# Batch 1's heads begin 16 slots behind batch 0's instead of 20, in both head-wise attentions

## The chip, the cores and the metric

One Trainium2 chip, all 8 of its cores. Each core runs the same program on 2 of the 16 batches. The time is device time in microseconds (us) of the slowest core; less is better. The engines of a core are PE (TensorE: matmuls and transposes; its weight loads are listed as PEld), DVE (VectorE), ACT (ScalarE), POOL (GpSimd) and SP (SyncE, which issues the transfers). They run their own instruction streams in order and wait for each other on semaphores.

## What is computed

Four residual layers one after the other, on x (16 batches, 256 tokens, 512 features) with a context of the same shape, all in float32:

- L0: 16-head cross attention, head size 32; queries of x, keys and values of the layer-normed context; softmax over the masked keys; output projection, added to x times tanh(gate).
- L1: one wide attention (one head of 512), added times alpha.
- L2: an RWKV block: a time mix with a recurrent scan, then a channel mix.
- L3: layer norm, 16-head cross attention with biases and mask, added to x; then layer norm, 512 to 2048, GELU, 2048 to 512, added to x.

The two head-wise attentions of L0 and L3 are what the change touches. Cut to what matters:

```
q, k, v = (split into 16 heads of 32)
attn = softmax(q @ k.T * scale + mask)
out = attn @ v
x = x + factor * (merge heads(out) @ Wo)
```

## The kernel before, in words

`attention(ph, first, start, ahead)` (line 368) is called as "A" for L0 and "E" for L3. A core has B = 2 batches of T = 256 tokens; H = 16. Matrix products in full precision are made of three: each operand is split into a high part, rounded by an ACT copy, and a low part, which DVE or POOL subtracts (in the trace names with hi and lo).

The order of the work is written out by hand in turns and slots. There are four turns (c = 0 to 3, `TURNS`), each of 20 slots (`SLOTS` = H + 4); each engine's program walks the same turns and slots and issues what it has in each. What a batch b does in turn c:

- `front` in turn b: projections to Q, K and V (lines 568, 722, 839). In slots 13 to 16 PE makes the two halves of V; DVE evicts them in slots 15 and 17; the last parts of Q and K are evicted in slots 11 to 14.
- heads in turn b + 1: slot s begins head s. PE makes the scores of two heads in every second slot (`scores`, line 468); DVE adds the mask and takes the minimum (`softmax`, line 783, custom operation at L792); ACT does the exponential (`exp`, line 659, at L666). LAG = 2 slots later PE transposes the head's probabilities (`transpose_p`, line 487, at L499) into the one PSUM bank `tb`, and DVE (even heads, L802) or ACT (odd heads, L676) copies them out. After every four heads PE multiplies them with V (`values`, line 512, at L524). So a batch's heads take slots 0 to 19, and in slots 16 to 19 they drain: only the last transposes, the spread of the reciprocals of the sums (`reciprocal` on DVE, line 905; `spread_sums` on PE through `tb`, L509; `copy_spread` on ACT, L683) and the last values are left.
- `out_part` in turn b + 2: DVE normalises oT (L920), ACT and DVE split it (L750, L890; slots 1 to 3), PE projects it with Wo in slots 4 to 7 in four halves, DVE adds the result to X in slots 7 and 9 (L899 in A, L903 in E).

From turn 2 on, `ahead` runs work of the next layer, at a position that counts on from slot 0 of turn 2: 20 x (c - 2) + s. In A it is `Fold`: the 1 MB weights of L1, which SP fetches as soon as batch 1's V is made, are split at 3, 5, 7 and 9 (ACT high, POOL low at L266), and eight products of 12 matmuls, 128x512 each, are made at 8 to 15 and evicted one slot later (L1784, L1790). In E it is `MlpFront` (line 1793): weights are split at `HIGH_AT`, batch 0's rows get their statistics at `STATS_AT` (DVE, then the root on POOL, L297 and L299), are normalised at `APPLY_AT` (L305), transposed at `XPOSE_AT` and the slot behind it (L208; ACT L1845, L1851; DVE L1855), and the eight parts of the up projection (24 matmuls each, L173) begin at `UP_AT`.

A turn's slots are no barrier: an engine goes on as soon as its waits allow. Each phase (A, B, C, D, E, F) ends in a barrier of all engines.

Of the kernel before, what the change touches and what calls it, by code (L numbers as in the profile page):

```python
# [85 lines left out]
def program(nc, d):  # L86
# [4 lines left out]
    with top:  # L91
# [276 lines left out]
        def attention(ph, first, start, ahead):  # L368
# [3 lines left out]
            with ctx:  # L372
# [44 lines left out]
                TURNS, SLOTS = range(B + 2), H + 4  # L417
                SPLIT_AT = {1: 2, 9: 3}
# [48 lines left out]
                def pe_program():  # L467
# [166 lines left out]
                    for c in TURNS:  # L634
                        for s in range(SLOTS):
                            heads = 0 <= c - 1 < B
                            if heads and s - LAG in (SPREAD_AT, H):
                                spread_sums(c - 1, (s - LAG) // H)
                            if heads and s < H and s % HP == 0:
                                scores(c - 1, s // HP)  # L640
                            if heads and LAG <= s < H + LAG:
                                transpose_p(c - 1, s - LAG)
                            if first and c == 0:
                                if s == 0:
                                    opening()
                            elif 0 <= c < B:
                                front(c, s)
                            if c >= 2:
                                out_part(c - 2, s)
                            if heads and s >= HG + LAG and (s - HG - LAG) % HG == 0:  # L650
                                values(c - 1, (s - HG - LAG) // HG)
                            if c >= B:
                                ahead.pe(s + SLOTS * (c - B))

                def act_program():
# [96 lines left out]
                    for c in TURNS:  # L752
                        for s in range(SLOTS):
                            heads = 0 <= c - 1 < B
                            if heads and s - LAG in (SPREAD_AT, H):
                                copy_spread(c - 1, (s - LAG) // H)
# [3 lines left out]
                            if heads and s < H:  # L760
                                exp(c - 1, s)
                            if heads and LAG <= s < H + LAG and (s - LAG) % 2:
                                copy_pT(c - 1, s - LAG)
# [12 lines left out]
                            if c >= B:  # L776
                                ahead.act(s + SLOTS * (c - B))

                def dve_program():
# [105 lines left out]
                    def out_part(o, s):  # L885
# [6 lines left out]
                        elif s in (7, 9):  # L892
# [29 lines left out]
                    for c in TURNS:  # L922
                        for s in range(SLOTS):
                            heads = 0 <= c - 1 < B
                            if heads and s < H:
                                softmax(c - 1, s)
                            if heads and LAG <= s < H + LAG and (s - LAG) % 2 == 0:
                                copy_pT(c - 1, s - LAG)
# [17 lines left out]
                            if c >= B:  # L946
                                ahead.dve(s + SLOTS * (c - B))

                def pool_program():
                    if not first:  # L950
                        POOL.wait_ge(*rows_in(2))
                    for c in TURNS:
                        for s in range(SLOTS):
# [6 lines left out]
                            if c >= B:  # L960
                                ahead.pool(s + SLOTS * (c - B))
# [831 lines left out]
        class MlpFront:  # L1793
# [3 lines left out]
            HIGH_AT = {4: 0, 7: 1, 10: 2, 13: 3, 17: 4}  # L1797
            STATS_AT, APPLY_AT, XPOSE_AT, UP_AT, NU = 9, 10, 11, 14, NI // 2
# [874 lines left out]
```

## Time and profile before

| | us |
|---|---|
| median of the runs | 674.37 (2 runs, 672.29 to 676.46) |
| the profiled execution | 674.27 |
| its span on the slowest core (core 5) | 672.5 |
| spans of the eight cores | 666.1 to 672.5 |
| PE busy in the span | 570.4 (85%) |
| DVE / ACT / POOL busy | 383.0 (57%) / 262.2 (39%) / 153.3 (23%) |

The profile is that of one execution on its slowest core; its times count from that core's first instruction. A row of windows gives, for a stretch, its length, each engine's busy time (with the count of instructions in brackets), then PEclk, the TensorE clock that was granted, as a share of 2.4 GHz, and the transfers. A row of the timeline gives the start, the length (for merged instructions from the first's start to the last's end), the engine, the line, what is written <- what is read, the shape, the count, and in square brackets how long the engine was idle before it and for whose result it waited. Matmuls are pipelined: the start of the next one lies ahead of the end of the one before, so that a cost is better read from start to start. Line numbers are those of the kernel before.

### The profile page before, as it was taken

To read this page: it belongs to the slowest core of one execution; us is meant where nothing else is said; L and a number is where in the kernel's file an instruction comes from. 1 tells how busy PE (TensorE), PEld (TensorE's weight loads), DVE (VectorE), ACT (ScalarE), POOL (GpSimd) and SP (SyncE) were. 2 spreads that over 40 slices of the span, in tenths; PEclk is the share of its full clock that TensorE was granted. 3 is DMA by queue.
4 is the path that set the end of the run, shared out by engine and by line. 5 is a ranking of instruction groups with operands and counts; after the bars stand their busy time and mean duration, and the time that the engine had idled before them with its cause. 6 is when DMAs were issued, how large, how long until landed. Compare 5 with 4: busy or idle time off the path is not lost. (4 is left out here: it accounts for less than half of the span.)

```text
span 672.5 us, 9071 instructions; the slowest of 8 cores (666.1 to 672.5 us)
## 1 busy us (share of the span) xinstructions
PE 570.4 (85%) x3417; PEld 439.4 (65%) x3417; DVE 383.0 (57%) x768; ACT 262.2 (39%) x611; POOL 153.3 (23%) x92
## 2 busy tenths in 40 slices
PE   2888979968978996999964389988989778988997
PEld 2876757747956783667631174647767657967996
DVE  3666555433356369989997864745665563146211
ACT  2737486423220221041341031324484774457320
POOL 1000045002000114766664500001000252421000
PEclk9889979989976897698955769997999787989999
DMA  7700170006600254444578406211001900040000
GB/s 232 213 1 1 22 230 0 1 2 160 207 0 2 73 126 117 125 125 99 129 176 216 133 0 199 83 28 39 1 1 33 330 15 1 1 140 1 33 1 31
DMA packets 31227, 56.02 MB, mean 83 GB/s; under 512 B 5888, under 2 KB 10608, under 8 KB 31184
## 3 DMA queue, kind: packets, MB, share of 16 engines
q1 hardware_dynamic: 30032, 54.40, 28.6%
q10 hardware_dynamic: 1152, 1.05, 0.6%
q8 instruction: 27, 0.44, 0.3%
q14 instruction: 16, 0.13, 0.1%
HBM read 53.35 MB, written 2.10 MB: 82 GB/s over the span
## 5 line engine op out<-in xcount | busy, mean ns | idle before, releaser
L1110 POOL TENSOR_TENSOR weights_raw<-C_S,C_rT 128x1024 f32<-128x1024 f32 x31 | 66.3, 2140 | 54.0 <-DVE C_K L1581 52.7
L266 POOL TENSOR_TENSOR weights_lo<-weights_raw,weights_lo 128x2048 fp32r<-128x2048 f32 x6 | 27.5, 4577 | 127.3 <-ACT weights_lo L260 127.3
L1165 PE MATMUL vbank<-C_mix,weights_raw 128*128 128x256 f32 x192 | 47.9, 408 | 0.0
L173 PE MATMUL bank<-E_sides_lo,weights_lo 128*128 128x256 f32 x312 | 42.5, 295 | 3.1 <-PEq L277 1.9
L1165 PEld LDWEIGHTS vbank<-C_mix,weights_raw 128*128 128x128 f32 x192 | 38.8, 206 | 8.9 <-issue 3.0
L666 ACT ACTIVATE A_late_raw<-A_late_raw,A_smin 128x256 f32<-128x256 f32 x64 | 32.0, 502 | 30.5 <-DVE A_smin L792 30.3
L173 PEld LDWEIGHTS bank<-E_sides_lo,weights_lo 128*128 128x128 f32 x312 | 40.2, 201 | 5.3 <-issue 3.9
L1571 DVE TENSOR_TENSOR weights_raw<-weights_raw,vbank 128x1024 f32<-128x1024 f32 x32 | 38.9, 1215 | 7.0 <-DMA weights_raw<-act_vT 6.6
L1272 PE MATMUL bank<-weights_raw,C_gather 128*32 128x256 f32 x256 | 24.3, 467 | 19.9 <-POOL weights_raw L1110 10.7
L666 ACT ACTIVATE E_late_raw<-E_late_raw,E_smin 128x256 f32<-128x256 f32 x64 | 32.0, 502 | 20.5 <-DVE E_smin L792 20.4
L792 DVE CUSTOM_DVE_ANT_0 A_late_raw<-vbank,A_late_raw 128x256 f32<-128x256 f32 x64 | 24.3, 419 | 27.3 <-PE vbank L483 27.3
L1591 DVE TENSOR_TENSOR_SCAN C_S<-bank,C_K 128x512 f32<-128x512 f32 x32 | 38.9, 1216 | 0.5 <-ACT bank L1353 0.5
L792 DVE CUSTOM_DVE_ANT_0 E_late_raw<-vbank,E_late_raw 128x256 f32<-128x256 f32 x64 | 24.3, 419 | 22.2 <-PE vbank L483 22.2
L2503 DVE TENSOR_TENSOR F_hp_lo<-F_h,F_hp_hi 128x512 fp32r<-128x512 f32 x16 | 11.9, 753 | 34.2 <-ACT F_hp_hi L2489 34.2
L499 PE MATMUL bank<-ident,E_late_raw 128*128 128x128 f32 x128 | 22.5, 304 | 10.4 <-DVE E_late_raw L802 4.5
L1272 PEld LDWEIGHTS bank<-weights_raw,C_gather 128*32 128x32 f32 x256 | 6.4, 120 | 32.4 <-issue 17.8
L499 PE MATMUL bank<-ident,A_late_raw 128*128 128x128 f32 x128 | 21.1, 290 | 7.0 <-DVE A_late_raw L802 3.5
L173 PE MATMUL bank<-A_sides_lo,weights_lo 128*128 128x256 f32 (+1 forms) x132 | 24.8, 342 | 1.8 <-DVE A_V L868 1.8
L499 PEld LDWEIGHTS bank<-ident,E_late_raw 128*128 128x128 f32 x128 | 15.4, 153 | 16.7 <-ACT E_late_raw L666 8.8
L1581 DVE TENSOR_TENSOR C_K<-weights_raw 128x508 f32<-128x508 f32 x32 | 25.1, 784 | 0.0
L499 PEld LDWEIGHTS bank<-ident,A_late_raw 128*128 128x128 f32 x128 | 14.8, 145 | 12.9 <-ACT A_late_raw L666 6.1
L1507 DVE SCALAR_TENSOR_TENSOR C_mix<-vbank,vectors,C_sx 128x256 f32<-128x256 f32 x32 | 13.4, 479 | 17.0 <-PE vbank L1177 17.0
(365 smaller groups left out, 1387.8 us busy)
## 6 DMA issues: line engine op xcount, KB each, us to landing
weights_raw<-act_vT SPq DMA_DIRECT2D x32, 512.0 KB
weights_raw<-in_L_xattn_fc_w SPq DMA_DIRECT2D x3, 1024.0 KB, 10.3
E_late_raw<-in_L_xattn_proj_w SPq DMA_DIRECT2D x2, 1024.0 KB, 9.3
Z_raw<-in_xT SPq DMA_DIRECT2D x2, 512.0 KB, 12.2
A_raw<-in_ctx SPq DMA_DIRECT2D x2, 512.0 KB, 9.1
A_late_raw<-in_L_WqT SPq DMA_DIRECT2D x4, 256.0 KB, 8.7
A_late_raw<-in_L_WkT SPq DMA_DIRECT2D x2, 512.0 KB, 10.5
A_late_raw<-in_L_WvT SPq DMA_DIRECT2D x2, 512.0 KB, 12.5
```

The lines of the kernel that those rows point to most:

```text
L173: ins = PE.matmul(out, lhs[x], rhs[y], start=first and i == 0 and j == 0, stop=last and i == n - 1 and j == 2)
L266: POOL.tensor_tensor(self.pairs[i][1], self.raws[i], self.pairs[i][0].bitcast(F32), ALU.subtract).then_inc(*self.lo.inc())
L499: ins = PE.transpose(tb[:, kt * T + t * P:kt * T + (t + 1) * P], sm[h % NS][:, t, kt * P:(kt + 1) * P], ident[:, :])
L666: ins = ACTE.activation(sm[h % NS][:, t, :], sm[h % NS][:, t, :], ACT.Exp, scale=-1.0, bias=smin_t[:, t, h:h + 1], accum_out=ssum[:, t, h: ...
L792: DVE.tensor_tensor_reduce(out=sm[h % NS][:, t, :], in0=sb[h % NS][:, t * T:(t + 1) * T], in1=mb[b % 2][:, :], scale=1.0, scalar=FMAX, op0 ...
L1110: engine.tensor_tensor(Vk[N % NV][:, :, :].rearrange("p j (t e) -> p j t e", e=2), Sx[N % NX][:, :, :, None].broadcast_to([P, JQ, TP, 2]), ...
L1165: ins = PE.matmul(bank[:, c * T:(c + 1) * T], w[:, k, m * P:(m + 1) * P], xT[:, k, :], start=k == 0, stop=k == KC - 1)
L1272: ins = PE.matmul(YB[32 * j:32 * (j + 1), G % 2 * T:(G % 2 + 1) * T], gather[:, q, :], Vk[N % NV][:, j, :], start=q == 0, stop=q == QN - 1)
L1507: ins = DVE.scalar_tensor_tensor(mf[i % 3][:, m, :], bank[c2][:, c * T:(c + 1) * T], stack[:, KC * f + m:KC * f + m + 1], sx[:, m, :], ALU ...
L1571: DVE.tensor_tensor(Vk[N % NV][:, :, :], Vk[N % NV][:, :, :], kb[g // 2][:, None, g % 2 * T:(g % 2 + 1) * T].broadcast_to([P, JQ, T]), ALU ...
L1581: DVE.tensor_tensor(Kp[N % NX][:, :, 1:TP], v[:, :, 0:T - 2:2], v[:, :, 1:T - 2:2], ALU.add).then_inc(*paired_dve.inc())
L1591: DVE.tensor_tensor_scan(Sx[N % NX][:, :, :].rearrange("p j t -> p (j t)"), WB[:, :], Kp[N % NX][:, :, :].rearrange("p j t -> p (j t)"), 0 ...
```

## The change

Turn 2 has 16 slots instead of 20. A batch's heads are found by a position that counts through all slots, and batch 1's begin 16 slots behind batch 0's: its heads 0 to 3 run in slots 16 to 19 of turn 1, and heads 4 to 15 in slots 0 to 11 of turn 2; its drain is in slots 12 to 15 of turn 2. In a slot that has a part of each batch, batch 0's comes first in each kind of step (spread, scores, transposes and so on). Turn 3 keeps 20 slots, and the positions of `ahead` go on from 16 there instead of 20. Exp waits for a reciprocal at heads 0 and 8 of batch 1 instead of at head 0 alone, as the sums of both batches lie in one tile. DVE's additions to X move from slots 7 and 9 to 6 and 8. In `MlpFront` statistics, apply and transposes come one position earlier, up parts two, two splits of weights one.

```diff
@@ -415,6 +415,20 @@
                 SPREAD_AT = 10
 
                 TURNS, SLOTS = range(B + 2), H + 4
+
+                def slots(c):
+
+                    return range(SLOTS if c < 2 or c == B + 1 else H)
+
+                def past_turn_1(c, s):
+
+                    return H * (c - 2) + s
+
+                def own_slots(c, s):
+
+                    at = SLOTS * c + s if c < 2 else 2 * SLOTS + H * (c - 2) + s
+                    return [(b, at - SLOTS - H * b) for b in range(B) if 0 <= at - SLOTS - H * b < SLOTS]
+
                 SPLIT_AT = {1: 2, 9: 3}
 
                 ld_msk = sig.two(f"{ph}_ld_msk")
...
@@ -632,14 +646,16 @@
                             proj_N(fb[t], wo, oTp, t, 2, 2, first=False).then_inc(*om.inc())
 
                     for c in TURNS:
-                        for s in range(SLOTS):
-                            heads = 0 <= c - 1 < B
-                            if heads and s - LAG in (SPREAD_AT, H):
-                                spread_sums(c - 1, (s - LAG) // H)
-                            if heads and s < H and s % HP == 0:
-                                scores(c - 1, s // HP)
-                            if heads and LAG <= s < H + LAG:
-                                transpose_p(c - 1, s - LAG)
+                        for s in slots(c):
+                            for b, n in own_slots(c, s):
+                                if n - LAG in (SPREAD_AT, H):
+                                    spread_sums(b, (n - LAG) // H)
+                            for b, n in own_slots(c, s):
+                                if n < H and n % HP == 0:
+                                    scores(b, n // HP)
+                            for b, n in own_slots(c, s):
+                                if LAG <= n < H + LAG:
+                                    transpose_p(b, n - LAG)
                             if first and c == 0:
                                 if s == 0:
                                     opening()
@@ -647,10 +663,11 @@
                                 front(c, s)
                             if c >= 2:
                                 out_part(c - 2, s)
-                            if heads and s >= HG + LAG and (s - HG - LAG) % HG == 0:
-                                values(c - 1, (s - HG - LAG) // HG)
+                            for b, n in own_slots(c, s):
+                                if n >= HG + LAG and (n - HG - LAG) % HG == 0:
+                                    values(b, (n - HG - LAG) // HG)
                             if c >= B:
-                                ahead.pe(s + SLOTS * (c - B))
+                                ahead.pe(past_turn_1(c, s))
 
                 def act_program():
                     if not first:
...
@@ -659,8 +676,8 @@
                     def exp(b, h):
 
                         g = b * H + h
-                        if h == 0 and b:
-                            ACTE.wait_ge(*rsum(2 * b))
+                        if h % HALF == 0 and b:
+                            ACTE.wait_ge(*rsum(2 * b - 1 + h // HALF))
                         for t in range(NT):
                             ACTE.wait_ge(*smin(2 * g + t + 1))
                             ins = ACTE.activation(sm[h % NS][:, t, :], sm[h % NS][:, t, :], ACT.Exp, scale=-1.0,
...
@@ -889,7 +908,7 @@
                             DVE.wait_ge(*hi_t(2 * o + c2 + 1))
                             DVE.tensor_tensor(chunk2(oTp[1], c2), chunk2(oT, c2), chunk2(oTp[0], c2).bitcast(F32),
                                               ALU.subtract).then_inc(*lo_t.inc())
-                        elif s in (7, 9):
+                        elif s in (6, 8):
                             t = s // 2 - 3
                             DVE.wait_ge(*om(2 * o + t + 1))
                             if first:
@@ -920,16 +939,18 @@
                         DVE.tensor_tensor(chunk2(oT, c2), as2(ob), chunk2(oT, c2), ALU.mult).then_inc(*normed.inc())
 
                     for c in TURNS:
-                        for s in range(SLOTS):
-                            heads = 0 <= c - 1 < B
-                            if heads and s < H:
-                                softmax(c - 1, s)
-                            if heads and LAG <= s < H + LAG and (s - LAG) % 2 == 0:
-                                copy_pT(c - 1, s - LAG)
-                            if heads and s in (HALF + 2, H + 1):
-                                reciprocal(c - 1, s // H)
-                            if heads and s == SPREAD_AT + LAG + 1:
-                                normalize(c - 1, 0)
+                        for s in slots(c):
+                            for b, n in own_slots(c, s):
+                                if n < H:
+                                    softmax(b, n)
+                            for b, n in own_slots(c, s):
+                                if LAG <= n < H + LAG and (n - LAG) % 2 == 0:
+                                    copy_pT(b, n - LAG)
+                            for b, n in own_slots(c, s):
+                                if n in (HALF + 2, H + 1):
+                                    reciprocal(b, n // H)
+                                if n == SPREAD_AT + LAG + 1:
+                                    normalize(b, 0)
                             if c >= 2 and s == 0:
                                 normalize(c - 2, 1)
                             if first and c == 0:
...
@@ -1794,8 +1815,8 @@
 
 
 
-            HIGH_AT = {4: 0, 7: 1, 10: 2, 13: 3, 17: 4}
-            STATS_AT, APPLY_AT, XPOSE_AT, UP_AT, NU = 9, 10, 11, 14, NI // 2
+            HIGH_AT = {4: 0, 7: 1, 9: 2, 12: 3, 17: 4}
+            STATS_AT, APPLY_AT, XPOSE_AT, UP_AT, NU = 8, 9, 10, 12, NI // 2
             LAST_BEFORE_OUT, GELU_AT = NU - 2, H + 8
 
             def __init__(self, ctx, split):
```

The loops of ACT and POOL, and DVE's call of `ahead`, are changed in the same manner as those shown.

## Rows read from the trace of the kernel before

**Rows 1.** Windows of the slowest core, parts of attentions A and E

```profile
core 5: us, PE busy (x) PEld busy (x) DVE busy (x) ACT busy (x) POOL busy (x), PEclk, DMA share, GB/s
77.81:82.58 4.77, 3.99 (x36) 2.72 (x35) 1.97 (x4) 1.20 (x2) 0.00 (x0) 1.00 0.09 20
82.58:90.08 7.50, 3.71 (x49) 2.86 (x45) 6.11 (x24) 5.82 (x20) 0.00 (x0) 0.88 1.00 277
90.08:96.20 6.12, 6.12 (x20) 4.84 (x21) 1.38 (x5) 5.21 (x11) 4.39 (x1) 0.59 0.96 311
96.20:134.59 38.39, 38.39 (x261) 29.53 (x261) 19.26 (x57) 22.12 (x56) 14.01 (x4) 1.00 0.02 5
134.59:141.37 6.78, 2.85 (x29) 1.61 (x28) 3.86 (x7) 2.94 (x5) 0.00 (x0) 1.00 0.01 2
141.37:149.52 8.15, 7.36 (x24) 5.57 (x24) 1.50 (x2) 0.00 (x0) 0.00 (x0) 0.79 0.00 0
514.81:527.07 12.26, 7.75 (x80) 5.64 (x78) 8.08 (x28) 7.02 (x22) 0.00 (x0) 0.92 0.64 188
539.90:549.15 9.25, 5.07 (x50) 3.31 (x49) 7.67 (x27) 7.42 (x21) 7.01 (x4) 1.00 0.00 1
549.15:561.40 12.25, 10.11 (x60) 6.98 (x60) 7.38 (x21) 9.11 (x22) 4.04 (x2) 0.50 0.01 1
```

**Rows 2.** Windows, middle of batch 0's heads in A, same columns

```profile
48.00:60.00 12.00, 9.49 (x95) 7.13 (x93) 8.45 (x30) 10.35 (x34) 0.00 (x0) 1.00 0.00 1
```

**Rows 3.** Chain that ended last, in order of time: start, us, what

```profile
594.95 8.24 DMA E_late_raw<-in_L_xattn_proj_w
```

**Rows 4.** Timeline of PE, end of turn 1 and start of turn 2, A

```profile
79.64 0.60 PE L499 MATMUL bank<-ident,A_late_raw 128*128 128x128 f32 x4
81.02 0.63 PE L509 MATMUL bank<-ident,A_late_raw 128*128 128x128 f32 x4 [0.78 <-ACT A_late_raw L676]
...
82.58 0.39 PE L483 MATMUL vbank<-A_K_hi,A_Q_hi 32*128 32x256 f32 x2
...
85.27 0.66 PE L499 MATMUL bank<-ident,A_late_raw 128*128 128x128 f32 x4 [1.36 <-ACT A_late_raw L666]
...
90.08 1.09 PE L499 MATMUL bank<-ident,A_late_raw 128*128 128x128 f32 x4 [1.26 <-ACT A_late_raw L676]
```

**Rows 5.** Timeline of PE in the dense part of A

```profile
100.50 1.62 PE L173 MATMUL bank<-weights_lo,A_late_lo 128*128 128x512 f32 x6
102.06 0.39 PE L483 MATMUL vbank<-A_K_hi,A_Q_hi 32*128 32x256 f32 x2
...
102.96 0.66 PE L499 MATMUL bank<-ident,A_late_raw 128*128 128x128 f32 x4
103.37 3.00 PE L173 MATMUL bank<-weights_lo 128*128 128x512 f32 x12
106.22 0.60 PE L499 MATMUL bank<-ident,A_late_raw 128*128 128x128 f32 x4
...
111.01 1.07 PE L524 MATMUL bank<-A_late_raw,A_V 128*32 128x256 f32 x16
```

**Rows 6.** Groups by line, A, 77.8 to 149.5: copies, shapes, busy us, mean ns

```profile
L666 ACT ACTIVATE A_late_raw<-A_late_raw,A_smin 128x256 f32<-128x256 f32 x32 | 16.0, 500 | 12.9 <-DVE A_smin L792 12.8
...
L802 DVE COPY A_late_raw<-bank 128x512 f32<-128x512 f32 x9 | 6.2, 688 | 4.8 <-PE bank L499 4.8
...
L676 ACT ACTIVATE A_late_raw<-bank 128x512 f32<-128x512 f32 x9 | 5.3, 590 | 7.7 <-PE bank L499 7.7
```

**Rows 7.** Timeline of POOL and DVE on the way to E's up projections

```profile
540.19 4.56 POOL L266 TENSOR_TENSOR weights_lo<-weights_raw,weights_lo 128x2048 fp32r<-128x2048 f32 x1 [5.82 <-ACT weights_lo L260]
...
545.02 0.71 POOL L299 TENSOR_TENSOR F_rstd<-F_rstd,mhalf 128x2 f32<-128x2 f32 x1
...
547.59 4.53 POOL L266 TENSOR_TENSOR weights_lo<-weights_raw,weights_lo 128x2048 fp32r<-128x2048 f32 x1 [1.86 <-ACT weights_lo L260]
...
550.61 2.06 DVE L1855 TENSOR_TENSOR E_sides_lo<-E_sides_raw,E_sides_lo 128x512 fp32r<-128x512 f32 x1 [2.87 <-ACT E_sides_lo L1851]
```

More of the change, by code:

```diff
@@ L752, in act_program @@
                     for c in TURNS:
[L753 to L756 removed]
+                        for s in slots(c):
+                            for b, n in own_slots(c, s):
+                                if n - LAG in (SPREAD_AT, H):
+                                    copy_spread(b, (n - LAG) // H)
                             if first and c == 1 and s == 4:
@@ L759, in act_program @@
                                 ACTE.activation(tg[:, :], gate[:, :], ACT.Tanh).then_inc(*ready.inc())
-                            if heads and s < H:
-                                exp(c - 1, s)
-                            if heads and LAG <= s < H + LAG and (s - LAG) % 2:
-                                copy_pT(c - 1, s - LAG)
+                            for b, n in own_slots(c, s):
+                                if n < H:
+                                    exp(b, n)
+                            for b, n in own_slots(c, s):
+                                if LAG <= n < H + LAG and (n - LAG) % 2:
+                                    copy_pT(b, n - LAG)
                             if first and c == 0:
@@ L776, in act_program @@
                             if c >= B:
-                                ahead.act(s + SLOTS * (c - B))
+                                ahead.act(past_turn_1(c, s))
                 def dve_program():
@@ L922, in dve_program @@
                     for c in TURNS:
-                        for s in range(SLOTS):
-                            heads = 0 <= c - 1 < B
-                            if heads and s < H:
-                                softmax(c - 1, s)
-                            if heads and LAG <= s < H + LAG and (s - LAG) % 2 == 0:
-                                copy_pT(c - 1, s - LAG)
-                            if heads and s in (HALF + 2, H + 1):
-                                reciprocal(c - 1, s // H)
-                            if heads and s == SPREAD_AT + LAG + 1:
-                                normalize(c - 1, 0)
+                        for s in slots(c):
+                            for b, n in own_slots(c, s):
+                                if n < H:
+                                    softmax(b, n)
+                            for b, n in own_slots(c, s):
+                                if LAG <= n < H + LAG and (n - LAG) % 2 == 0:
+                                    copy_pT(b, n - LAG)
+                            for b, n in own_slots(c, s):
+                                if n in (HALF + 2, H + 1):
+                                    reciprocal(b, n // H)
+                                if n == SPREAD_AT + LAG + 1:
+                                    normalize(b, 0)
                             if c >= 2 and s == 0:
@@ L946, in dve_program @@
                             if c >= B:
-                                ahead.dve(s + SLOTS * (c - B))
+                                ahead.dve(past_turn_1(c, s))
                 def pool_program():
@@ L952, in pool_program @@
                     for c in TURNS:
-                        for s in range(SLOTS):
+                        for s in slots(c):
                             if c >= 2 and not first and s in (2, 4):
@@ L960, in pool_program @@
                             if c >= B:
-                                ahead.pool(s + SLOTS * (c - B))
+                                ahead.pool(past_turn_1(c, s))
                 sp_program()
```

## The prediction

> **What bounds the kernel now.** I read the windows view first, cut at the starts of the instructions that open each part of the two head-wise attentions, called A (first layer) and E (last layer) [rows 1]. A dense part is one where PE is busy for its whole length at clock 1.00, as 96.20 to 134.59. A sparse part is one where PE waits: 82.58 to 90.08, where it is busy for 3.71 of 7.50 us, 134.59 to 141.37 (2.85 of 6.78), and in E 539.90 to 549.15 (5.07 of 9.25). Behind each the granted clock falls: 0.59 in 90.08 to 96.20, 0.79 in 141.37 to 149.52, 0.50 in 549.15 to 561.40, where 0.50 is 1.2 of 2.4 GHz. The second view, the same windows over the middle of batch 0's heads in A, shows PE busy for 9.49 of 12 us, with the clock at 1.00 throughout [rows 2]. Last, the chain that ended last begins right behind E, with a transfer whose issue follows the barrier [rows 3]: every phase ends in a barrier, so what A and E save shifts all that follows as a block.
>
> The change removes no instruction. It can only fill the sparse parts and spare the slow clock behind them. In A, from the first instruction of slot 16 of turn 1 (77.81) to the last (149.52), 71.7 us, the dense part excepted, I count: 0.8 us idle before 82.58, 3.8 us before 90.08, 2.2 us of slow clock before 96.20, 4.3 us idle before 141.37 and 1.6 us of slow clock behind it: 12.7 us that could go in A.
>
> **What the chain of one head costs.** PE, DVE and ACT take turns on the single transpose bank tb: PE transposes a head, DVE or ACT copies it out, PE may transpose the next. The barest instance is the transpose of head 15 at 79.64 and the next use of tb at 81.02, with one ACT copy between: 1.38 us [rows 4]. Batch 1's heads 0 to 2 begin their transposes at 85.27 and, two slots on, 90.08: 2.4 us a slot, and each waits for ACT [rows 4]. ACT has 1.0 us of exp per head (two of 500 ns) and a copy of 0.6 for every second one, DVE the other copies, 0.69 [rows 6]. PE's own share is small. From starts in the dense part [rows 5]: scores of two heads 0.90 (102.06 to 102.96), one head's transposes 0.41 (to 103.37), one fold product 2.85 (to 106.22), half an output projection 1.56 (100.50 to 102.06), values of four heads 1.07. A head is 0.45 + 0.41 + 0.27 = 1.1 us of PE, so with no filler the chain, not PE, sets a slot.
>
> **The change in A, part by part.** (1) Slot 16 of turn 1 has a V projection of 1.56; head 0's and 1's scores go in front of it (0.90). The last Q and K parts of batch 1 are evicted at slots 12 and 14, so these scores don't wait. Batch 0's head 15 is then transposed at 77.81 + 0.90 + 0.41 + 1.56 = 80.7 instead of 79.64: one us of drain paid. (2) Slots 17 to 19 hold almost nothing now; heads 1 to 3 run there. Batch 0's last ACT copy is now queued behind an exp, and PE's spread, values and next scores behind that copy. (3) Turn 2's slots 0 to 3 have no filler before or after; now heads 4 to 7 run there. So seven slots in a row, from head 15's transposes to those of batch 1's head 6, go at the chain's pace. Its cost can't be read off: the ends are 1.38 (bare) and 2.4 us a slot (measured with the same operations, including the normalisation and its splits, which fall in two of the seven). I take 2.2, nearer to 2.4, as five of the seven lack those extras but all have both batches' or two heads' exps in ACT's order: head 6 at 80.7 + 7 x 2.2 = 96.1. Before it is at 102.96 (slot 8). (4) What is left then: before, from 102.96 to 149.52, 46.56 us. After, four output halves more (6.24), as they now lie behind head 6 instead of ahead of it. (5) The last four fold products now lie beside batch 1's drain. Before, the last product was followed by two transposes, spread and values (0.82 + 0.6 + 1.07 = 2.5 us) in 6.78, 4.3 us idle; after, those are ahead of it, and behind it come its own eviction on ACT, then two splits of oT on ACT and DVE in turn (five operations of 0.6 to 0.7): 3.1 us. That gives 1.2. (6) With so short a gap the last projections stay at full clock: 8.15 becomes 4 x 1.56 less overlap plus 0.75, about 6.6: 1.6. Sum: 96.1 + 46.56 + 6.24 - 1.2 - 1.6 = 146.1 against 149.52. **A gives 3.4 us**, if the clock holds in the seven slots. Bounds by the pace: at 2.4 it gives 2.0, at 1.4 it gives 9.
>
> The added wait of exp for head 8 on batch 0's second reciprocal is nothing: that reciprocal runs in slot 17, seven slots earlier. The moved SP issues are not moved in time (they wait for the V projections, 1 us later); the X additions, one slot earlier, free the fold's banks before product 0. POOL's splits of the L1 weights are behind ACT at slots 3, 5, 7, 9 as before, 4.6 us each; they now have 4 slots fewer of heads ahead, yet start no earlier than slot 3, so two of them end about when product 0 wants them (within 0.5 us).
>
> **The change in E.** The same start: slot 16's transposes start at 514.81, 437.0 us behind those of A at 77.81 [rows 1], so head 6 comes at 96.1 + 437.0 = 533.1, and slot 4 with it, instead of at about 527.07 (where the slow clock of the outputs begins, as 90.08 in A), 6.0 later. Slots 4 and 5 then lack the slow clock (2.2), so slot 7 is 3.8 us later than before. There the way to the MLP begins: POOL's second split, then the reciprocal root behind it on POOL's queue (ends 544.75 and 545.73 [rows 7]), apply, turn, scale, split, and the first up projection at 561.40. After: the root ends at 549.5. From it to the first up part are now slots 9 to 12 instead of 10 to 14; before they took 15.7 us, 3.1 a slot, at half clock. Four slots at 3.1 are 12.4; without the two heads' softmax that the last of them lacks I take 11.9: first up part at 561.4, as before. It can lie between 9.5 (only the links themselves) and 15.7. Behind it all is dense until 594.5, minus the two heads' transposes (0.82) that are now ahead. **E gives 0.8 us**, between -3 and +4. GELU, the kept copies and the last output projection keep their order, and PE is full there, so the four slots taken out of the turn cost and give nothing.
>
> **Sum.** 3.4 + 0.8 = 4.2. The profiled execution took 674.27 us (span 672.5) and the median of the two runs is 674.37, so there is nothing to correct: 670.2.
>
> **The rivals.** (a) The clock falls in the seven slots all the same. Their PE work is 13 pieces, 8.6 us plus some 0.2 of drain each for eight that stand alone: 10.2 of 15.4 us, 66%, between the 79% of rows 2, which held it, and the 49% and 55% of rows 1, which did not. Then slots 4 and 5 cost their 2.2 us again, in A and in E: 670.2 + 4.4 = 674.6. The Trainium skill ("TensorE: Matmul & The Clock Gate", section "A second HAM failure mode: psum-queue depth-cycling") says that frequent short idles between groups of matmuls are enough to re-throttle, with no long stall: that speaks for (a); the trace agrees for 539.90 to 549.15, whose idles are about 1 us each, and not for rows 2.
>
> (b) Slower: the two batches hinder each other in the chain. ACT does an exp ahead of each old copy, DVE a softmax ahead of each old copy and reciprocal, and under a fallen clock every transposition is longer (1.09 at 90.08 against 0.66). At 2.8 us a slot instead of 2.2, over 14 slots, that is 8.4, with the clock's 4.4: 683.0. It decides from a pace of 2.5 on (14 x 0.3 = 4.2, the whole gain). For it: each handoff in rows 4 waits for ACT. Against it: rows 2, where heads and fillers together run with PE at 79%.
>
> (c) Faster: the interleaving hides latencies, since two independent chains share the slots; pace 1.8 gives 14 x 0.4 = 5.6: 664.6. For it: before, 3.8 us idle with only one chain. Against: one tb bank.
>
> (d) POOL gets in the way in E. DVE's split of oT-sized operands, 128x512 with two SBUF inputs, took 2.06 us while POOL's 4.53 us split ran from 547.59 to 552.12 and ended 0.55 behind it [rows 7]. With the split one slot earlier and apply one slot earlier, a whole 4.6 can fall on the way to the up part: 674.8. The Trainium skill ("SBUF — State Buffer", section "🔬 SBUF: two separate sides") calls the port pair of DVE and GpSimd an exclusive lock for the whole instruction, which by its wording would block DVE until POOL is done; the trace agrees in that row.
>
> **How the numbers follow.** Forecast 0.36, (a) 0.27, (b) 0.13, (c) 0.13, (d) 0.09, the rest 0.02. The range from 663 to 679 takes in the forecast, (a), (d), (c) and the lighter half of (b), and the 2 us either way by which the two runs of before differ from their median. Two per cent, about what a measurement of this kernel tells from no change, is 13.5 us: the whole 12.7 us of A would have to go and some of E's too, or the pace to rise above 3. Faster 0.03, same 0.94, slower 0.03.
>
> **What would show it.** Right: head 6 of batch 1 transposed 15 us behind batch 0's head 15, clock 1.00 in turn 2's slots 4 and 5, about 3 us between last fold product and last output projection, that at 1.00; A's span 3.4 us shorter; root in E 3.8 us later, first up part at nearly the same place. Wrong: a PEclk of 0.5 to 0.6 around 90 or 527 (a), an idle DVE split beside a POOL split (d), or A's dense part starting past 98 (b) or ahead of 94 (c).

## The result, and the profile after

The median went from 676.40 us (10 runs) to 682.79 us (11 runs, 678.43 to 685.51). Three of the ten runs of before (689.96 to 733.16), and some cores of the profiles of e7, e8 and e11 in B, C or F, were in a slower state with a lower granted clock: such runs are in no ratio, and of those three profiles only A and E are read. The ratio is 1.0111, 95% interval 1.0081 to 1.0141, or about 7.5 us. That is less than 2%, but clear of the noise. The forecast was 670.2 with a range of 663 to 679, so it had the wrong sign, and the time lies outside the range. The profiled execution took 684.14 us, with a span of 682.4 on core 2.

The slowest of eight cores scatters, so I also cut each core's span at the issue of the transfers that open B, C, D, E and F and took the mean of the eight cores.

| mean of 8 cores, us | to B's start (A) | B | C | D | E | F | span |
|---|---|---|---|---|---|---|---|
| before | 148.2 | 52.1 | 202.4 | 44.1 | 144.4 | 77.7 | 668.9 |
| after | 151.7 | 52.1 | 203.5 | 44.1 | 147.75 | 77.95 | 677.15 |

A lost 3.5 where 3.4 was to be gained, and E lost 3.4 where 0.8 was to be gained. C moved by 1.1, but it has the same code in both and lies between 200.3 and 203.5 in the other profiles that can be read there, so nothing is read from it. A and E repeat within 0.8 us where their code is the same, but for one pair named below.

The windows of the slowest core after, in the columns of [rows 1], for A and then E:

```profile
77.00:84.00 7.00, 5.89 (x49) 4.54 (x48) 3.48 (x13) 3.31 (x11) 0.00 (x0) 1.00 0.17 35
84.00:90.00 6.00, 5.02 (x40) 2.94 (x39) 3.42 (x15) 3.88 (x13) 0.00 (x0) 0.72 0.93 294
90.00:96.00 6.00, 4.60 (x52) 3.14 (x52) 4.71 (x19) 4.77 (x16) 0.00 (x0) 1.00 1.01 323
96.00:102.00 6.00, 5.46 (x38) 4.46 (x39) 2.47 (x12) 6.00 (x12) 3.72 (x1) 1.00 0.13 49
102.00:106.00 4.00, 4.00 (x32) 2.56 (x30) 3.97 (x5) 1.43 (x5) 4.00 (x2) 1.00 0.00 0
106.00:110.00 4.00, 0.22 (x1) 0.00 (x0) 3.04 (x6) 1.27 (x5) 1.42 (x1) 0.78 0.00 0
110.00:114.00 4.00, 3.55 (x21) 3.03 (x22) 0.78 (x4) 2.96 (x4) 1.82 (x1) 0.50 0.01 2
114.00:118.00 4.00, 4.00 (x11) 3.12 (x11) 2.64 (x7) 1.81 (x8) 2.74 (x1) 0.50 0.02 4
...
557.00:575.00 18.00, 11.23 (x61) 9.05 (x62) 6.73 (x19) 10.73 (x22) 9.53 (x4) 0.59 0.00 1
```

The slow stretch of 90.08 to 96.20 [rows 1] is gone: on this core the clock is 1.00 from 90 to 106, turn 2's slots 4 and 5 included, as forecast. It had fallen before that, in 84 to 90, where batch 1's first heads run beside batch 0's drain. But a new hole stands at 106 to 110, in which PE does 0.22 us of work, and behind it the clock is 0.50 for 8 us. The timeline of PE, as in [rows 4], shows the pace of the heads and then the hole:

```profile
80.50 0.60 PE L513 MATMUL bank<-ident,A_late_raw 128*128 128x128 f32 x4
...
83.67 0.66 PE L513 MATMUL bank<-ident,A_late_raw 128*128 128x128 f32 x4
...
96.54 0.63 PE L513 MATMUL bank<-ident,A_late_raw 128*128 128x128 f32 x4 [0.93 <-ACT A_late_raw L693]
...
104.60 1.62 PE L173 MATMUL bank<-weights_lo,A_late_lo 128*128 128x512 f32 x6
110.45 1.09 PE L523 MATMUL bank<-ident,A_late_raw 128*128 128x128 f32 x4 [4.23 <-ACT A_late_raw L693]
...
113.81 5.15 PE L173 MATMUL bank<-weights_lo 128*128 128x512 f32 x12
```

Batch 0's head 15 is transposed at 80.50, batch 1's head 0 at 83.67 and its head 6 at 96.54. From head 15 to head 6 this core takes 16.0 us, five others 15.3, and the mean of the eight is 15.6. The clock over that stretch is 0.89 on seven cores. On core 4 it is 0.80, and there it is still 0.68 in the 6 us behind head 6.

The 4.23 us of idle time before 110.45 is put down to ACT, but ACT had itself been idle for 5.30 us before its exp at 108.73, for DVE's softmax. So the reader looks at DVE and POOL in the same stretch, in their timelines:

```profile
98.28 9.14 POOL L266 TENSOR_TENSOR weights_lo<-weights_raw,weights_lo 128x2048 fp32r<-128x2048 f32 x2 [65.18 <-ACT weights_lo L260]
```

```profile
102.03 0.69 DVE L821 COPY A_late_raw<-bank 128x512 f32<-128x512 f32 x1
102.63 0.24 DVE L928 RECIPROCAL A_rsum<-A_ssum 128x16 f32<-128x16 f32 x1
102.91 4.79 DVE L932 COPY A_late_raw<-A_rsum 128x512 f32<-128x512 f32 x1
107.62 0.74 DVE L918 SCALAR_TENSOR_TENSOR X<-bank,tanh_gate,X 128x512 f32<-128x512 f32 x1
108.28 0.41 DVE L811 CUSTOM_DVE_ANT_0 A_late_raw<-vbank,A_late_raw 128x256 f32<-128x256 f32 x1
```

The copy at L932 spreads batch 1's first reciprocals over 512 columns, so that PE can transpose them. It took 4.79 us and ended at 107.70, 0.28 behind the second of POOL's two splits, which ran without a gap from 98.28 to 107.42. Half of that block is 4.57, so the second split began at about 102.85, and the copy became ready just behind that. The same copy took 2.10 before, also until 0.28 behind a split of POOL, and 0.43 in E, where no split ran beside it. These are POOL and then DVE before:

```profile
109.33 4.60 POOL L266 TENSOR_TENSOR A_sides_lo<-A_sides_raw,A_sides_lo 128x2048 fp32r<-128x2048 f32 x1 [1.45 <-ACT A_sides_lo L260]
```

```profile
112.11 2.10 DVE L913 COPY A_late_raw<-A_rsum 128x512 f32<-128x512 f32 x1
...
545.72 0.43 DVE L913 COPY E_late_raw<-E_rsum 128x512 f32<-128x512 f32 x1
```

All eight cores agree: 2.09 to 2.12 before; after, 4.74 to 4.80 on seven cores. It was 3.48 on core 4, where the second split began later (101.86) and the copy became ready 1.40 into it (103.26). In E after, POOL and then DVE, where [rows 7] has those of before:

```profile
543.05 4.60 POOL L266 TENSOR_TENSOR weights_lo<-weights_raw,weights_lo 128x2048 fp32r<-128x2048 f32 x1 [65.55 <-ACT weights_lo L260]
...
557.19 0.71 POOL L299 TENSOR_TENSOR F_rstd<-F_rstd,mhalf 128x2 f32<-128x2 f32 x1
560.26 4.52 POOL L266 TENSOR_TENSOR weights_lo<-weights_raw,weights_lo 128x2048 fp32r<-128x2048 f32 x1 [2.37 <-ACT weights_lo L260]
```

```profile
546.52 1.42 DVE L932 COPY E_late_raw<-E_rsum 128x512 f32<-128x512 f32 x1
...
564.24 1.09 DVE L1876 TENSOR_TENSOR E_sides_lo<-E_sides_raw,E_sides_lo 128x512 fp32r<-128x512 f32 x1 [3.89 <-ACT E_sides_lo L1872]
```

Here too the copy, now 1.42 (1.78 or 1.79 on six other cores), ends 0.29 behind a split, and the split of the normed rows ends 0.55 behind another one. The first up part starts at 569.63, 48.3 us behind slot 16's first scores (521.35), and takes 5.49 us; before the two were 46.6 and 3.72. As means of the eight cores, E's 3.4 us are 2.3 from E's start to the first up part (111.2 before, 113.5 after) and 1.1 from there to F's start, by the slower clock.

E has a third such meeting, near its end. The fifth split of the MLP's weights now lies beside DVE's last split of oT, which takes 4.68 us on all eight cores instead of 0.69. POOL and then DVE:

```profile
591.61 4.61 POOL L266 TENSOR_TENSOR E_QK_lo<-E_QK_raw,E_QK_lo 128x2048 fp32r<-128x2048 f32 x1 [16.26 <-ACT E_QK_lo L260]
```

```profile
592.09 4.68 DVE L909 TENSOR_TENSOR E_late_lo<-E_late_raw,E_late_lo 128x512 fp32r<-128x512 f32 x1 [3.99 <-ACT E_late_lo L767]
```

PE was still busy with up parts until the output projection began at 597.51, without an idle between them, so this one cost nothing.

### The profile page after: what moved, and what is told of

Read it like the earlier page. It is cut to its first block and busy times, and to the rows that moved or that the text cites. A ratio compares the mean times of both kernels' runs of the same rounds, so it can differ in the third digit from the quotient of the medians.

```text
span 682.4 us, 9073 instructions; the slowest of 8 cores (671.6 to 682.4 us)
## 1 busy us (share of the span) xinstructions
PE 571.8 (84%) x3417; PEld 440.5 (65%) x3417; DVE 389.8 (57%) x768; ACT 262.1 (38%) x611; POOL 153.5 (22%) x92
## 5 line engine op out<-in xcount | busy, mean ns | idle before, releaser
L1131 POOL TENSOR_TENSOR weights_raw<-C_S,C_rT 128x1024 f32<-128x1024 f32 x31 | 66.4, 2142 | 54.9 <-DVE C_K L1602 52.8
L173 PE MATMUL bank<-E_sides_lo,weights_lo 128*128 128x256 f32 x312 | 45.3, 309 | 4.2 <-PEq L277 1.9
L173 PEld LDWEIGHTS bank<-E_sides_lo,weights_lo 128*128 128x128 f32 x312 | 43.3, 216 | 6.0 <-issue 3.1
L2524 DVE TENSOR_TENSOR F_hp_lo<-F_h,F_hp_hi 128x512 fp32r<-128x512 f32 x16 | 11.9, 755 | 34.2 <-ACT F_hp_hi L2510 34.2
L173 PEld LDWEIGHTS bank<-A_sides_lo,weights_lo 128*128 128x128 f32 x132 | 20.6, 206 | 4.8 <-issue 3.1
```

The lines of the kernel that those rows point to most:

```text
L173: ins = PE.matmul(out, lhs[x], rhs[y], start=first and i == 0 and j == 0, stop=last and i == n - 1 and j == 2)
L1131: engine.tensor_tensor(Vk[N % NV][:, :, :].rearrange("p j (t e) -> p j t e", e=2), Sx[N % NX][:, :, :, None].broadcast_to([P, JQ, TP, 2]), ...
```

## The experiments

My theory after the result: PE's hole in A is the spread copy, held until the split ends that POOL is running; in E the same copy and DVE's split of the normed rows are held for shorter times. The rivals: the interleaving itself costs, because two batches share ACT, DVE and one transpose bank; or the clock falls from the interleaving. Ratios are against the kernel before on the same chip, A and E are the mean stretches as in the table.

**e1 and e2: the two attentions one at a time.** A lead of 16 slots in only one of them, and the other with 20 and the MLP's old slots:

```
LEAD = H if first else SLOTS        # e1; e2: H if not first
... LEAD * (c - 2) + s ...          # in place of H * (c - 2) + s
```

> Only A has its batches 16 slots apart; E and its MLP positions are as before. In the two profiles A takes 3.1 us longer (mean of the eight cores, 113.4 to 116.5 us from its first scores to the start of the next phase) and E 2.7 us longer (120.0 to 122.7). If the two losses are separate, this kernel has the first alone: about 3 us above before in all, A near 116.5, E near 120. If A's loss upsets the phases behind it (the clock, or transfers), the total is nearer to the 7 us of the whole change.

> Only E has its batches 16 slots apart. Separate losses: A near 113.4, E near 122.7, some 2.7 us above before in all. Together with the other run the two should add up to the whole change, about 7.5 us.

e1: 1.0059 (1.0032 to 1.0086), A 151.7, E 144.8. e2: 1.0062 (1.0029 to 1.0096), A 147.7, E 147.5. Each attention loses by itself, as much as in the changed kernel, and the two losses add up: 0.59% and 0.62% against 1.11%. Neither is a knock-on of the other.

**e3: the copy away from POOL's path.** The first spread copy of each batch goes to ACT; nothing else is changed.

```
-DVE.tensor_copy(spread, rsum_t[:, :, 0:HALF, None].broadcast_to(...)).then_inc(*spread_out.inc())
+ACTE.activation(spread, rsum_t[:, :, 0:HALF, None].broadcast_to(...), ACT.Copy).then_inc(*spread_act.inc())
```

> The changed kernel, but the first of the two copies that spread the reciprocals of a batch (head sums 0 to 7) is made by ACT instead of DVE, in both attentions. Port theory: DVE's copy took 4.79 us in A instead of 0.43, as it was held up by a POOL split of 4.6 us that began just before it, and softmax, exp and PE behind it stood still (PE 4.2 us idle, then clock 0.50 for 8 us, which doubled the first product, 5.15 for 2.98 us). Then this run takes A from 116.5 to about 109 us, E by 1 or 2 us, and the total falls below before. Rival, the seven slots at the chain's pace hinder each other: then the copy's place changes little, A stays at 114 or more, and the added 0.6 us of ACT in slot 10 even costs.

1.0032 (0.9982 to 1.0082); A 145.7, E 145.7. The two attentions answer as the theory asks, but the whole did not fall below before, as I had expected. On core 5 the timelines of POOL, of ACT and of PE show the copy at 0.63 us inside POOL's second split (101.91 to 106.53), and product 0 at its usual 2.99:

```profile
101.91 4.62 POOL L266 TENSOR_TENSOR weights_lo<-weights_raw,weights_lo 128x2048 fp32r<-128x2048 f32 x1 [1.28 <-ACT weights_lo L260]
```

```profile
103.30 0.63 ACT L701 ACTIVATE A_late_raw<-A_rsum 128x512 f32<-128x512 f32 x1
```

```profile
106.48 0.60 PE L524 MATMUL bank<-ident,A_late_raw 128*128 128x128 f32 x4
108.33 0.63 PE L514 MATMUL bank<-ident,A_late_raw 128*128 128x128 f32 x4 [0.34 <-ACT A_late_raw L709]
108.71 2.99 PE L173 MATMUL bank<-weights_lo 128*128 128x512 f32 x12
```

The hole is gone, and A is 6.0 shorter than in the changed kernel, 2.5 shorter than before. This can be split at the start of fold product 0 (mean of eight cores). From there to B's start it is 46.3 us before, 40.3 after and 39.4 in e3; product 0 starts at 101.9, 111.4 and 106.3. So 5.1 of the 6.0 us are the hole and what waits for it, and 0.9 is the slow clock in and behind product 0.

**e5: the same edit on the kernel before**, as a control.

> The kernel before, with the first spread copy of each batch on ACT, as in the run on the changed kernel where A fell from 151.7 to 145.7 us (mean of the eight cores, start of the run to the start of the second phase). Port theory: before, the copy met POOL once, in A, for 2.10 us instead of 0.43, inside the dense part where PE had products to do; so nothing is gained, A stays at 148.2 and E at 144.4, within 0.5 us each, and the total at 1.00. If instead the edit is good by itself, whatever the distance of the batches, A falls here by several us too, and what the run on the changed kernel showed says little about the change.

1.0029 (0.9985 to 1.0073); A 147.5, E 145.1 (before 148.2 and 144.4), which is the scatter of repeats. Moving the copy to ACT brings at most 0.7 in A by itself, so e3's gain of 6.0 comes from the collision that it removes.

**e4: the splits moved instead of the copy.** The copy stays on DVE, the second split of the fold's weights comes one slot later, and so do the third and the fourth:

```
-HIGH_AT = {3: 0, 5: 1, 7: 2, 9: 3}
+HIGH_AT = {3: 0, 6: 1, 8: 2, 10: 3}
```

> The changed kernel, with the four splits of L1's weights in A at positions 3, 6, 8 and 10 instead of 3, 5, 7 and 9, so that POOL's first split is not followed at once by its second. Port theory: the copy, ready at about 102.9 us, finds POOL free and takes 0.43 us; no stall of 4 us, clock at 1.00 there; but the second split ends some 2 to 3 us later, on which the first product waits: A at 111 to 114 us. Rival (pace of the seven slots): A only gets later, 117 or more, as the products wait for their weights.

1.0018 (0.9990 to 1.0046); A 147.3, E 147.3. POOL, DVE and PE on core 5:

```profile
97.05 4.61 POOL L266 TENSOR_TENSOR weights_lo<-weights_raw,weights_lo 128x2048 fp32r<-128x2048 f32 x1 [64.75 <-ACT weights_lo L260]
103.77 4.56 POOL L266 TENSOR_TENSOR weights_lo<-weights_raw,weights_lo 128x2048 fp32r<-128x2048 f32 x1 [2.11 <-ACT weights_lo L260]
```

```profile
101.90 0.43 DVE L932 COPY A_late_raw<-A_rsum 128x512 f32<-128x512 f32 x1
```

```profile
108.39 4.61 PE L173 MATMUL bank<-weights_lo 128*128 128x512 f32 x12 [0.97 <-POOL weights_lo L266]
```

The same instruction on the same engine took 0.43 us, because it fell between two splits (101.66 to 103.77). That is the sharpest evidence for the theory. The delay of the second split then costs something of its own: product 0 waits 0.97 for it (0.95 to 0.97 on all cores), and A gains less than in e3. On this core product 0 took 4.61 us, at a clock of 0.57 in 108 to 112; on six others it took 3.0 to 3.1.

**e6 and e9: the collision put into the kernel before.** If the copy that waits for POOL is the cause, a longer wait must do harm without any change of the heads. e6 had HIGH_AT 3, 5, 9, 10 and e9 3, 5, 8, 9.

> The kernel before (20 slots), with A's splits at positions 3, 5, 9 and 10 instead of 3, 5, 7 and 9, so that POOL's third and fourth split of 4.6 us follow each other and the spread copy of slot 10 is caught by them. Port theory: the copy takes 4 to 9 us instead of 2.10 and PE runs dry behind it: A rises from 148.2 by 3 us or more, at an unchanged distance of the batches. Rival (the distance of 16 slots is what costs): the copy may be long, but A stays within 1 us of 148.2.

> The kernel before, with the third split of the fold's weights one slot later, so that GpSimd has the third and fourth splits back to back around the moment at which VectorE spreads batch 1's reciprocals in A. Theory (the copy is held by GpSimd's split, and GpSimd's next queued split takes the operands again before the copy can): GpSimd runs about 107.5 to 112.1 and 112.1 to 116.7, the copy, ready at about 112, takes 4.5 to 4.8 us instead of 2.1, and A (to the start of B) grows from 148.2 by 1 to 3 us; less than the 3.5 of the changed kernel, since the copy lies in the dense part here, where PE has a fold product to do meanwhile. Rival (the long copy comes from batch 0's drain beside batch 1's heads, by whatever else the new order brings): the copy stays at 2.1 us or below and A at 148.2 within 0.5.

e6 missed its aim, and its two runs give no ratio. The copy took 2.10 to 2.13 as before, and A was 147.9. But its profile answers another question. POOL and DVE on core 2:

```profile
108.76 4.62 POOL L266 TENSOR_TENSOR weights_lo<-weights_raw,weights_lo 128x2048 fp32r<-128x2048 f32 x1 [7.91 <-ACT weights_lo L260]
113.41 4.74 POOL L266 TENSOR_TENSOR A_sides_lo<-A_sides_raw,A_sides_lo 128x2048 fp32r<-128x2048 f32 x1
```

```profile
111.54 2.12 DVE L913 COPY A_late_raw<-A_rsum 128x512 f32<-128x512 f32 x1
```

Here the next split followed 0.03 us behind the first while the copy was waiting (its high part from ACT was there 0.05 before the first ended). The copy still ended 0.28 behind the first (113.66 against 113.38), and the second took 4.74 instead of 4.60. So the waiting copy got in between the two. The idea in the expectation of e9, that the queued split takes the operands again before the copy can, is borne out by no run, and e6 speaks against it; in every long copy here what counts is how early in one split it became ready.

e9 hit its aim: 1.0043 (1.0015 to 1.0072), A 150.4, E 144.45. POOL and DVE on its core 5:

```profile
104.25 4.62 POOL L266 TENSOR_TENSOR weights_lo<-weights_raw,weights_lo 128x2048 fp32r<-128x2048 f32 x1 [4.83 <-ACT weights_lo L260]
108.82 4.59 POOL L266 TENSOR_TENSOR A_sides_lo<-A_sides_raw,A_sides_lo 128x2048 fp32r<-128x2048 f32 x1
```

```profile
109.84 0.24 DVE L909 RECIPROCAL A_rsum<-A_ssum 128x16 f32<-128x16 f32 x1
110.12 3.57 DVE L913 COPY A_late_raw<-A_rsum 128x512 f32<-128x512 f32 x1
```

The copy, ready 1.30 us into the second split, took 3.57 and ended 0.28 behind that split's end (113.41). It was 3.57 to 3.60 on all eight cores, below the 4.5 to 4.8 expected, since it became ready later in the split than I had reckoned. A lost 2.2 with the heads' order untouched. From the start of product 0 to B's start are now 48.7 instead of 46.3. On core 5 PE had fold products to do and waited only 1.15 us there, against 4.23 in the changed kernel; where the rest went is not traced. The edit also makes the weights later, but in e6 they come later still and A did not grow, which speaks against that as the cause.

**e10: E's bracket opened.** The third split of the MLP's weights two slots later:

```
-HIGH_AT = {4: 0, 7: 1, 9: 2, 12: 3, 17: 4}
+HIGH_AT = {4: 0, 7: 1, 11: 2, 12: 3, 17: 4}
```

> The changed kernel with the third split of the MLP's weights two slots later (11 instead of 9), so that E's second and third splits on GpSimd no longer bracket VectorE's split of the normed rows. Theory (E's loss is that bracket and the slow clock behind it): VectorE's split of the normed rows goes back to about 0.7 us, the first up part starts 1 to 2 us earlier than 48.3 us behind slot 16, E is 145.5 to 146.5 us instead of 147.75, A unchanged at 151.7, the whole about 1.5 us shorter than the changed kernel. Rival (E's loss is the spread copy behind the low part of the second split, together with the root queued behind it): E stays at 147 to 148; the split of the normed rows alone is on no path.

E 146.2 instead of 147.75, A 151.75. DVE and then PE on core 5 show the split of the normed rows back at 0.69 and the first up part at 4.46 instead of 5.49:

```profile
559.35 0.69 DVE L1876 TENSOR_TENSOR E_sides_lo<-E_sides_raw,E_sides_lo 128x512 fp32r<-128x512 f32 x1 [3.75 <-ACT E_sides_lo L1872]
```

```profile
564.34 4.46 PE L173 MATMUL bank<-E_sides_lo,weights_lo 128*128 128x256 f32 x24 [1.12 <-DVE E_sides_lo L1876]
```

So 1.6 of E's loss goes with that edit: as means, 0.5 up to the first up part and 1.1 behind it, by the clock. That all of it is the bracket is not shown, since the edit also takes ACT's part of the split (1.90 us) out of the way of the exp of head 14. The whole, 1.0131 (1.0058 to 1.0204) from four runs, is too wide to tell 1.6 us.

**e7 and e8: both collisions removed.** e7 is the changed kernel with e3's and e10's edits; e8 has the lead of 16 in A alone, with e3's edit.

> The changed kernel with the spread copy on ACT and, in E, the third split of the MLP's weights at position 11 instead of 9. In the changed kernel that split takes 1.90 us of ACT (558.29) ahead of exp of head 14 and 4.52 us of POOL (560.26 to 564.78), and DVE's split of the normed rows ended 0.55 us behind it (564.24, 1.09 us), with PE idle for 4.1 us. Theory: this is what is left of E's loss; E falls from 145.7 (ACT copy alone) to 144 or below. Rival: the way through the root, apply, turn and two splits sets E by itself, with fewer slots of cover; then E stays at 145.7 within 0.5.

> A with 16 slots, E with 20 and its MLP positions as before, spread copy on ACT in both: what the runs so far point to as the best. By their parts, A 145.7 and E 144.4 against 148.2 and 144.4 in the kernel before: 2.5 us less in all, ratio 0.996. If the phases between take back what A gives (in the run with the ACT copy the third phase was 1.1 us longer than before), the ratio is 1.00.

e7: 0.9992 (0.9957 to 1.0028), A 146.1, E 145.1. e8: 0.9998 (0.9968 to 1.0027), A 145.4, E 144.7. Against before, A gains 2.1 and 2.8; against e5, which also has the copy on ACT, 1.4 and 2.1. E gains nothing with the lead of 16: 145.1 against 144.4 before and 145.1 in e5. In e7 the first up part starts at 111.2 behind E's start, as before, and what is left is the slower clock behind it (5.2 to 5.4 us for that part instead of 3.7). I had expected 144 or below in E for e7, and a ratio of 0.996 for e8; both missed. Neither kernel beats the one before by an amount that can be told from none.

**e11: both tables of splits spaced**, e4's and e10's edits together.

> The changed kernel with both tables of the splits spaced: the fold's highs at slots 3, 6, 8, 10 and the MLP's at 4, 7, 11, 12, 17; no instruction is added or moved to another engine. Theory (what the change lost is GpSimd's splits meeting VectorE's copies, and the overlap itself gives about as much as its own costs): A 147.3 as with the fold's table alone, E 145.5 to 146.5, the whole 1.000 of before within 0.003. Rival (the overlap itself costs, by the chain or the clock): both tables together still leave it 0.5% or more slower than before.

A 145.85 and E 146.4 answer to the theory, but the whole came out at 1.013 (1.0052 to 1.0207) from only three executions. That is on the side of the rival, which asked for 0.5% or more. A is here 1.4 shorter than in e4 with the same code; that is the one pair which repeats worse than 0.8, and why is open. As a version to use it is not confirmed.

**The whole, by the mean of the eight spans.** This mean scatters less than the slowest core. Over the same executions as the ratios it is 676.9 after and 668.5 to 668.9 before, on the three chips of the experiments: a loss of about 8. Against before on the same chip it is 4.1 longer in e1, 4.4 in e2, 0.7 in e3, 1.7 in e4, 2.7 in e9 and 3.4 in e11, and 0.8 and 0.3 shorter in e7 and e8. So removing the collision in A, and the copy's wait in E, takes back nearly all of the loss.

## Why the prediction was wrong, point by point

- **The pace of the seven slots held.** Head 15 was transposed at 80.50 (forecast 80.7), head 6 of batch 1 at 96.54 (96.1): 16.0 us on this core and 15.6 in the mean, where 15.4 was forecast. Rival (b) needed 2.5 and is out; that its 683.0 is close to the measured 682.79 is chance.
- **The clock, in part.** At turn 2's slots 4 and 5 it is 1.00 on seven cores, as forecast. But within the seven slots it fell on every core (0.72 in 84 to 90 on core 2). So rival (a)'s fall came, and the pace of 15.6 us holds with it; the price that (a) named, in slots 4 and 5, was paid on core 4 alone (0.68).
- **What follows in A held.** The gap behind the last fold product is 2.62 (forecast 3.1). The last projections take 5.73 at full clock (7.36 before), or 6.5 with the addition to X behind them (forecast 6.6). In e3, from product 0 to B's start, 6.9 us are saved. Without the collision A gains 2.1 to 2.8 (e3, e7, e8, e11) where the forecast was 3.4, so the size was off by about 1 us; the mean pace accounts for 0.2 of it.
- **That savings shift all that follows as a block held only in part.** In e3 B took 52.8 us instead of 52.1: on three cores it was 54.4, at a clock of 0.87 instead of 0.93 or 0.97. Whether its earlier start does that is not shown; two cores of e9, where B starts later, have it too.
- **The step that failed, and set the sign, is the sentence on POOL in A**: "they now have 4 slots fewer of heads ahead, yet start no earlier than slot 3, so two of them end about when product 0 wants them (within 0.5 us)". It asked when the splits are done and not what they hold up meanwhile. In the new order slot 6 of turn 2, where DVE spreads batch 1's reciprocals, lies beside the splits of slots 3 and 5. Missing from the sum was a term of 6.0 us (e3 against the changed kernel), 5.1 of hole and 0.9 of slow clock.
- **Rival (d) had the mechanism but not the place.** It was looked for in E alone, at the split of the normed rows, and priced up to 4.6 with a chance of 0.09. In E that part costs 1.6 (e10). The trace of before had the sign for A as well, in a row that the prediction does not use: the copy at 2.10 us in A against 0.43 in E. It also took the four slots less of E's turn to cost nothing; the 4.68 us of DVE's last split of oT, which came with them, cost nothing only because PE had work.
- **In E** the way from the root to the first up part took 11.7 us (forecast 11.9), but the root ended 36.55 behind slot 16 instead of 34.7, and the clock behind it was slower. Moving the spread copy to ACT gives back 2.05 (e3), moving the third split 1.6 (e10), both 2.65 (e7). With both the first up part is where the forecast put it, and E is still 0.7 longer than before: the sum had no term for the slow clock behind the start of the up parts. The 0.8 forecast for E never appears.

Split by the experiments, the loss is: in A -2.5 by the overlap and +6.0 by the collision; in E about +0.7 that stays and +2.65 that the two edits take back. That makes the 6.85 of the table's A and E by construction. It is to be held against about 8 in the mean span and 7.5 by the ratio, so some 1 us lies in the other phases, above all in C, and is not explained.

What stays open: why e11's whole is slower than its A and E say, why B is longer in e3, how E's 1.6 divides between DVE's wait and ACT's, and what moves C by some 3 us between executions of the same code.

## What to carry over

Before moving one engine's work against another's, list for DVE every instruction that stretched beside a GpSimd operation in the trace of before, and look where each of them lands beside GpSimd's operations in the new order: the price is what is left of the one that is running. A helper engine's long operations have two due times: the one at which their result is wanted, and the one by which they must be off the operands that DVE needs. Where a gain of 3 us is at stake, one such meeting behind which PE has nothing to do costs more than all of it, and the clock that falls in the hole adds to the price.

## What the runs showed of the hardware

A DVE copy from SBUF to SBUF, 128x512, took 0.43 us alone and 1.42, 2.10, 3.57 and 4.79 beside a GpSimd split of 128x2048, in every case until 0.28 or 0.29 us behind that split's end: it is held for what is left of the GpSimd instruction. A DVE subtraction of two SBUF operands, 128x512, took 0.69 alone and 1.09, 2.06 and 4.68 beside a split, until 0.55 behind its end. The copy of 4.79 became ready 0.06 us into the second of two splits (102.91 against a boundary at 102.85) and waited for nearly all of that one. A copy that was already waiting at such a boundary got in there, and the next split took 4.74 instead of 4.60 (e6).

Not every DVE instruction is held. The copy from PSUM at 102.03 ran in 0.69 inside a split, and the reciprocal of 128x16, SBUF to SBUF, in 0.24 (109.84 in e9), as long as alone. The Trainium skill ("SBUF — State Buffer", section "🔬 SBUF: two separate sides") calls the port pair that the two share an exclusive lock, which goes for the whole instruction to whichever starts first, and names the DVE instructions that take it: those in a 2-port mode, and those with two SBUF inputs against a GpSimd operation that reads SBUF. The trace agrees for the subtractions, which have two SBUF inputs; that the copy ran in a 2-port mode and the reciprocal did not is not shown by any run here. ACT made the same copy in 0.63 beside a running split (e3).

On core 2 the granted clock was 0.72 in 84 to 90, where batch 1's first heads run beside batch 0's drain, and 1.00 in 90 to 96, with PE busy for 4.60 of 6.00 us. It fell to 0.50 behind the one idle of 4.23 us and stayed there from 110 to 118, although PE was busy for 7.55 of those 8 us. In e3, without that idle, it was 1.00 from 102 to 118 on core 5.
